# A selective scan in sixteen states: ten and six, or eleven and five, between two teams of engines

## The edit

The set of states whose inputs GpSimd makes and whose products VectorE makes has five members where it had six, and they lie three apart. The rest, now eleven, take the other way. The sizes of the buffer of B rows (`brow`) and of the diagonal matrices (`table`) follow from the two counts.

```diff
     TB = L // P
-    VN = (2, 5, 7, 10, 13, 15)
+    VN = (2, 5, 8, 11, 14)
     GN = tuple(n for n in range(NST) if n not in VN)
     NV, NGN = len(VN), len(GN)
     CRING, SRC, DAS, DBXS, HS, HCS, TILES3 = 4, 6, 2, 2, 3, 4, 3
```

## The computation

```python
dt = softplus(einsum('bkrl,kdr->bkdl', dts, w_dt) + b_dt)
A = -exp(A_log)
def step(h, inp):
    x_l, dt_l, B_l, C_l = inp
    da = exp(dt_l[..., None] * A)
    h = da * h + (dt_l * x_l)[..., None] * B_l[:, :, None, :]
    y = einsum('bkdn,bkn->bkd', h, C_l)
    return (h, y)
```

## Baseline

| | us |
|---|---|
| median of three runs | 5521.75 (5517.24 to 5523.02) |
| the profiled execution | 5513.56 |
| its span | 5511.6 |
| TensorE busy, whole span | 4535.0 |
| VectorE busy, whole span | 3762.3 |
| ScalarE busy, whole span | 2728.8 |
| GpSimd busy, whole span | 3111.5 |

### Profiler output for the unedited kernel

The page is one execution under the profiler, slowest core; times in us unless marked ns, Lnnn a source line. Parts: engine busy times, 40 slices in busy tenths (PEclk is TensorE's granted clock), DMA queues, the critical chain, the costliest instruction groups (busy, mean ns, idle before and its releaser), DMA issues. The chain is left out here.

```text
span 5511.6 us, 78977 instructions
## 1 busy us (share of the span) xinstructions
PE 4535.0 (82%) x29564; PEld 3829.7 (69%) x29564; DVE 3762.3 (68%) x3366; ACT 2728.8 (50%) x4179; POOL 3111.5 (56%) x1558
## 2 busy tenths in 40 slices
PE   7887888888878888888888887659999787099993
PEld 4446777777777777777877776338888554099992
DVE  3446999999999999999999998333333223066662
ACT  1236665666566566656665563115444211156661
POOL 0007998989989889889999887200000000533335
PEclk8888999999999999999999998769999877599995
DMA  1126666666676566756766765411000000345543
GB/s 62 77 114 203 223 217 220 218 227 213 206 235 217 200 223 221 234 197 214 234 220 199 241 204 169 149 59 72 1 0 1 31 0 1 114 180 187 186 177 95
DMA packets 244243, 859.98 MB, mean 156 GB/s; under 512 B 27434, under 2 KB 48690, under 8 KB 234802
## 3 DMA queue, kind: packets, MB, share of 16 engines
q1 hardware_dynamic: 226274, 751.74, 40.3%
q0 software_dynamic: 17664, 104.12, 5.3%
HBM read 773.96 MB, written 81.79 MB: 155 GB/s over the span
## 5 line engine op out<-in xcount | busy, mean ns | idle before, releaser
L851 POOL TENSOR_TENSOR sc_hc<-sc_hst,sc_crow 128x1024 f32<-128x1024 f32 x640 | 1509.0, 2366 | 295.5 <-DVE sc_hst L892 271.7
L892 DVE TENSOR_TENSOR_SCAN sc_hst<-sc_da,sc_ring 128x1024 f32<-128x1024 f32 x640 | 1446.6, 2276 | 163.8 <-PE sc_ring L645 62.6
L645 PE MATMUL sc_ring<-sc_table,sc_ut 128*128 128x128 f32 x10240 | 1329.5, 286 | 93.1 <-DVE sc_hc L900 39.5
L645 PEld LDWEIGHTS sc_ring<-sc_table,sc_ut 128*128 128x128 f32 x10240 | 1262.9, 201 | 143.9 <-issue 111.0
L665 PE MATMUL sc_yps<-sc_ident,sc_hc 128*128 128x128 f32 x8192 | 1070.2, 281 | 303.1 <-POOL sc_hc L851 302.6
L665 PEld LDWEIGHTS sc_yps<-sc_ident,sc_hc 128*128 128x128 f32 x8192 | 939.3, 144 | 408.0 <-POOL sc_hc L851 357.9
L844 POOL TENSOR_TENSOR sc_dbx<-sc_dtx,sc_brow 128x1024 f32<-128x1024 f32 x384 | 910.3, 2371 | 0.1
L892 DVE TENSOR_TENSOR_SCAN sc_ring<-sc_ring,sc_dbx 128x1024 f32<-128x1024 f32 x384 | 873.9, 2276 | 7.6 <-POOL sc_dbx L844 6.8
L772 ACT ACTIVATE sc_da<-sc_dt,sc_nega 128x1024 f32<-128x1024 f32 x640 | 726.5, 1142 | 305.2 <-DVE sc_hst L892 299.2
L772 ACT ACTIVATE sc_ring<-sc_dt,sc_nega 128x1024 f32<-128x1024 f32 x384 | 427.6, 1114 | 692.8 <-DVE sc_hst L892 425.7
L900 DVE TENSOR_TENSOR sc_hc<-sc_ring,sc_crow 128x1024 f32<-128x1024 f32 x384 | 470.2, 1225 | 50.2 <-DMA sc_crow<-scratch_rows 19.8
(11 more groups left out here) (248 smaller groups left out, 5470.9 us busy)
## 6 DMA issues: line engine op xcount, KB each, us to landing
sc_crow<-scratch_rows SPq DMA_DIRECT2D x1024, 512.0 KB, 4.7
sc_brow<-scratch_rows SPq DMA_DIRECT2D x96, 512.0 KB, 6.0
sc_src<-scratch_xc SPq DMA_DIRECT2D x64, 512.0 KB, 5.5
scratch_sorted<-so_zero SPq DMA_DIRECT2D x40, 256.0 KB, 4.6
mo_xr<-scratch_sorted SPq DMA_DIRECT2D x40, 256.0 KB, 8.4
scratch_y<-mo_yo SPq DMA_DIRECT2D x40, 256.0 KB, 8.3
scratch_sz<-fr_sz SPq DMA_DIRECT2D x4, 2048.0 KB, 11.5
scratch_xc<-fr_xco SPq DMA_DIRECT2D x4, 2048.0 KB, 6.2
```

The lines of the kernel that those rows point to most:

```text
L645: mm = pe.matmul(out[:, t * P:(t + 1) * P], ut[:, g % 2, t, :], table[:, r, t, :], start=True, stop=True)
L851: pool.tensor_tensor(hc[:, U % HCS, :], hst[:, grank(U) % HS, :], crow[:, U % CRING, :], ALU.mult).then_inc(s_hg, 1)
L892: dve.tensor_tensor_scan(ordered(out), ordered(decay), ordered(inputs), 0.0, ALU.mult, ALU.add).then_inc(s_h, 1)
```

## Measured

The edit cost 0.81% of the run time.

The kernel became slower. The median of four runs is 5565.76 us (5559.98 to 5570.74) against 5521.55 us for the kernel before (5517.24 to 5523.02); the ratio is 1.0081, with a 95% interval of 1.0064 to 1.0098. The span of the profiled execution grew from 5511.6 to 5565.1 us.

What follows compares the result with a forecast made beforehand. VectorE was taken to bound the scan stage; of the 1.22 us saved a group, 0.95 was counted on after new waits, 61 us in all, giving 5461 us, between 5420 and 5525.

Steps and rivals of the forecast that it cites:

- VectorE loses one product of 1.22 us a group: Scan stage: VectorE loses one multiplication by the C row, 1.22 us a group; its scan of 2.28 us stays.
- The even spacing helps; the close pairs 5, 7 and 13, 15 are a burden: Scan stage: two GpSimd states and one VectorE state cost VectorE 8.1 us, GpSimd 7.1 us, without the close pairs.
- Some of the gain goes into new waits, 0.27 of 1.22 us: Scan stage, three engines level: new waits take part of the 1.22 us, leaving 0.95 us a group, 61 us.
- GpSimd gains and loses nothing: Scan stage: GpSimd trades one product for another of the same length, staying at 42.2 us a group.
- The other side: TensorE's queue waits in order for GpSimd's products: Scan stage: TensorE keeps 6.5 us idle, period 48.6 us; 5655 us at worst, about 5545 with a fifth; slower: chance 0.15.
- TensorE's eleventh set of inputs, 2.08 us: Scan stage: TensorE gains one set of 16 input matmuls a group, 2.08 us, and stands at 42.1 us.
- ScalarE gains eight small table operations and has room: Scan stage: ScalarE takes on eight small table operations and has room for them; no time was given.

## Review

### Why the prediction was wrong

The main cause: at state 6 of each group GpSimd runs its two operations for the next group's step sizes, 4.7 us in one piece, so its product of state 6 is late, and TensorE, which works in a fixed order, waits for it. In the kernel before, the next state whose inputs stand behind that wait is 11, because state 10 is one of the six that GpSimd feeds; VectorE wants those inputs a scan and a product later, they are there 2.4 us ahead of it (this and the other means here are of groups 4 to 59 in the traces), and the wait is hidden. The change makes 10 a state that TensorE feeds, and VectorE stands idle ahead of its scan for 3.01 us a group where it was 0.12. With only the inputs of state 10 put ahead of the wait in TensorE's order the changed kernel took 5496.91 us and not 5565.76, and that idle time was 0.37 us.

- *VectorE loses one product of 1.22 us a group.* Right in size: 320 products of 1225 ns in place of 384.
- *The even spacing helps; the close pairs 5, 7 and 13, 15 are a burden.* This is the step that failed. The places 7 and 10 were a cover for GpSimd's delay: in the kernel before too the product of state 6 began 3.04 us behind its scan (3.84 in the changed kernel), but VectorE did not pay for it. With six states as before, and only 7 and 10 moved to 8 and 11, the kernel took 5648.73 us, 2.4% more than before; what each of the two moves costs by itself, no run shows.
- *Some of the gain goes into new waits, 0.27 of 1.22 us.* Mis-sized: the new idle time is 2.03 us a group. The estimate spread each engine's work evenly over a group; the two operations for the step sizes are a lump, and a lump decides by what is next behind it.
- *GpSimd gains and loses nothing.* Right in its sum (3111.5 and 3115.6 us busy), and no comfort: VectorE's 469.85 us of 500 looked like the bound, yet from state 4 to state 9 GpSimd ran behind it, with products that began 1.5 to 3.0 us behind their scans. The Trainium skill's page Perfetto Trace Analysis (Identifying the Most-Contended Engine) takes the engine with the highest occupancy as the one to improve first. Here that was VectorE at 94%, and one product a group less on it gave 0.8% more time with the new places and no less time with the old ones (ratio 1.0017). The Trainium skill's page Perfetto Trace Analysis (Optimization Strategy) also has one look at the gaps on an engine and at what ends them; the trace agrees, as the gap ahead of state 10 (3.01 us, 2.32 of it ended by TensorE's inputs) is the loss.
- *The other side: TensorE's queue waits in order for GpSimd's products.* The right mechanism, priced wrongly: the prediction gave it TensorE's mean idle time of 6.5 us a group and held it for unlikely. That 5565.76 us lies between its two figures, 5545 (a fifth of 133 us in fact gives 5548) and 5655, is luck: TensorE did not keep its idle time, which fell to about 5.1 us a group (446.69 us busy of 500, at a period of 47.41). The sum of those waits fell too, from 197.0 to 159.3 us in 2000, while the loss appeared. What counts is which instruction stands behind one wait and when it is wanted.
- *TensorE's eleventh set of inputs, 2.08 us.* Right in size (1354.7 us for 650 sets), and not the cause: five states in the old places 2, 5, 7, 10 and 13, with eleven sets too, took 5526.28 us.
- *ScalarE gains eight small table operations and has room.* It gains two a group, as the tables are built once for four groups, and it has room in the mean (322.81 us busy of 500). Yet in the new places its decays for the scans that TensorE feeds end 48.1 us of VectorE's idle time in 2000 us, where they ended 0.8 before: in one group of four they come 2.3 us late for state 7 and again for state 10. The prediction put this at nothing.

The run with five states in the old places also shows that the gain was not there for the taking: without the idle time ahead of state 10 the kernel is still no faster than before (ratio 1.0017). In its trace VectorE, when it adds a finished group to the output, waits 1.0 us a group for the last sum; no run takes that apart. GpSimd's two operations are what opens the gap at state 10: one state later in GpSimd's order they leave 0.61 us there, but 1.53 ahead of state 11, and the kernel takes 5559.1 us. Cut to 64 of 1024 positions, which leaves out part of the computation, they leave 0.62 us, and the changed kernel takes 5450.66 us; the kernel before with the same cut takes 5487.32. With the lump gone the five states in their new places win.

### What to carry to other kernels

Before a repeating pattern is evened out, find the lump that breaks its rhythm, here two operations of a group on one engine, and ask what the irregular places stand next to; they may be the cover for it. For every wait of an engine that works in order, name the next result behind the wait and when its reader wants it; sums of waits and shares of busy time do not tell that. And where the cause is late work on a third engine, moving it within the order may only move the idle time.

### What the runs showed of the hardware

TensorE pays for its wait twice. In one group of the kernel after TensorE waits 4.05 us, up to 2041.08 us, for GpSimd's product of state 6; the eight matmul instructions that add it then take 1.97 us, and the sixteen that make the inputs of state 10 take 3.62 us, where 1.04 and 1.95 are usual. Four windows around that place (length, busy time of TensorE, its weight loads, VectorE, ScalarE and GpSimd, granted clock, DMA):

```profile
2028.00:2036.00 8.00, 7.77 (x71) 7.57 (x70) 7.97 (x5) 4.40 (x5) 6.70 (x3) 1.00 0.53 186
2036.00:2041.00 5.00, 1.03 (x10) 0.84 (x8) 4.96 (x4) 1.67 (x3) 4.92 (x4) 0.86 0.04 16
2041.00:2046.00 5.00, 4.92 (x23) 4.92 (x24) 1.68 (x1) 1.85 (x2) 5.00 (x4) 0.50 0.53 181
2046.00:2051.00 5.00, 5.00 (x46) 5.00 (x45) 4.45 (x2) 1.21 (x2) 4.06 (x2) 0.96 0.64 241
```

After a stretch in which TensorE was busy 1.03 of 5 us the granted clock is 0.50, the lower of its two levels (1.2 and not 2.4 GHz), and it is back in the stretch after. The Trainium skill's page TensorE: Matmul & The Clock Gate (Part 1) has the clock follow how busy the engine was just before; the trace agrees, with 0.50 here. Over groups 4 to 59 the sum of state 6 takes 1.68 us on the average and the inputs of state 10 take 2.87, 1.6 us more than the usual lengths of the two together. Both stand between the late product and the scan of state 10, so that up to half of VectorE's 3.01 us of idle time there may go with the clock; this is an estimate from the trace, and no run holds the clock fixed. With the inputs of state 10 put ahead of the wait they took 2.03 us.
